# The last attention scores 128 keys instead of 256, in full fp32, and GpSimd adds the rotated query's two parts

### Which function is being tuned?

```python
itok_BxS_0_1023 = jax.random.randint(key, (4, 256), 0, 128, jnp.int32)   # seg_id below

def _L3_xattn_ref(q, kv, seg_id, ...):          # H, HD, KVC, QC, R, LOOKBACK = 16, 128, 64, 96, 64, 8
    kv_c = kv @ W_kvc
    q_c = q @ W_dq
    q_nope = (q_c @ W_uq).reshape(b, lq, H, HD).transpose(0, 2, 1, 3)
    q_rope = (q_c @ W_qr).reshape(b, lq, H, R).transpose(0, 2, 1, 3)
    k_nope = (kv_c @ W_uk).reshape(b, lk, H, HD)
    v = (kv_c @ W_uv).reshape(b, lk, H, HD)
    k_rope = kv_c @ W_kr
    q_rope, k_rope = _rope(q_rope, lq), _rope(k_rope, lk)
    scores = (einsum('bhqd,bkhd->bhqk', q_nope, k_nope) + einsum('bhqr,bkr->bhqk', q_rope, k_rope)) * scale
    good = (k_ids <= seg_id[:, :, None]) & (k_ids >= seg_id[:, :, None] - LOOKBACK)
    attn = softmax(where(good[:, None, :, :], scores, NEG), axis=-1)
    return einsum('bhqk,bkhd->bqhd', attn, v).reshape(b, lq, H * HD) @ W_o
```

### What was edited?

A batch's queries now meet its first 128 keys alone. Keys, scores, probabilities, values and the output matrix are kept in fp32 without a high and a low part, and one matmul takes the place of three. `Segments` tests whether a segment number is outside 0 to 127; its result joins the test that picks the branch `few`. The other branch computes everything again with the wide functions of before (`keys_wide`, `l3p_wide`, `l3x_wide`). The sum of the query's cosine and sine products moves from VectorE to GpSimd. The order of TensorE's work in a step changes: it turns a whole step's probabilities at once, then makes the query, then the scores. The core of the diff:

```diff
 NONE = 8 * 1024
+NEAR, BAD = 128, 1024.0
...
     m.Bwh, m.Bwl = [a("Bw" + n, [P, 8, 256], F32R) for n in "hl"]
+    a = Room(nc, fifth)
+    m.Q6 = [a(f"Q6{i}", [P, 2, 256]) for i in range(2)]
+    m.qs6 = [a(f"qs6{i}", [P, 256]) for i in range(2)]
+    m.sc6n = [a(f"sc6n{i}", [P, 4, 128]) for i in range(3)]
+    m.p6n = [a(f"p6n{i}", [P, 4, 128]) for i in range(5)]
+    m.mn6n, m.su6n, m.ri6n = [[a(f"{n}6n{i}", [P, 4]) for i in range(5)] for n in ("mn", "su", "ri")]
+    m.pt6n = [a(f"pt6n{i}", [P, 2, 256]) for i in range(3)]
+    m.op6 = [a(f"op6{i}", [P, 256]) for i in range(2)]
     a = Room(nc, fifth)
...
+class Segments:
+    def __init__(self, nc, m, sig):
+        self.nc, self.m = nc, m
+        self.seg = sig("segment", 4)
+        self.turned, m.segments_checked = self.seg.at(2), self.seg.at(4)
+
+    def vector(self):
+        V, m, seg = self.nc.vector, self.m, self.seg
+        V.wait_ge(*m.ld_seg.at(16))
+        V.tensor_copy(m.segf[:], m.seg[:]).then_inc(seg.sem, 1)
+        V.wait_ge(*seg.at(1))
+        V.tensor_scalar(m.segf[:], m.segf[:], -1.0, 4.0, ALU.mult, ALU.add).then_inc(seg.sem, 1)
+        V.wait_ge(*seg.at(2))
+        V.tensor_scalar(m.bad[:, 0, :], m.segf[:], 4.0 - (NEAR - 1), BAD, ALU.is_lt, ALU.mult).then_inc(seg.sem, 1)
+        V.tensor_scalar(m.bad[:, 1, :], m.segf[:], 4.0, BAD, ALU.is_gt, ALU.mult).then_inc(seg.sem, 1)
+
...
+def keys(nc, io, m, sig):
...
+    def tensor(k):
+        if k == 3:
+            T.wait_ge(*m.w6l.at(1))
+            for c in range(2):
+                i = mm3(T, B[1][:], m.kvch[:, c, :], m.kvcl[:, c, :], m.CTh[:, :, c, near], m.CTl[:, :, c, near],
+                        c == 0, c == 1)
+            i.then_inc(lat.sem, 1)
+        if k in (5, 6):
+            if k == 5:
+                T.wait_ge(*kv.at(1))
+            else:
+                T.wait_ge(*turned.at(1))
+            T.matmul(B[1][:], m.krf[:, k - 5, :], m.KL[low, :], start=True, stop=True).then_inc(rope.sem, 1)
+        if k == 9:
+            T.wait_ge(*turned.at(2))
+            for t in range(4):
+                i = T.transpose(B[1][:, t * 64:t * 64 + 64], m.KL[low, t * NEAR:t * NEAR + NEAR], m.ident[low, low])
+            i.then_inc(rows.sem, 1)
+        if k == 10:
+            T.wait_ge(*m.ahead[1024].hd.at(2 * NT))
+            T.wait_ge(*m.uqld.at(32))
+            for q in range(2):
+                m.tensor_absorb(q)
+            T.wait_ge(*m.uvld.at(32))
+            for q in range(2):
+                m.tensor_join(q)
...
+    def scalar(k):
+        if k == 4:
+            A.wait_ge(*m.tabld.at(80))
+            A.wait_ge(*seg.turned)
+        if 4 <= k < 12:
+            A.activation(m.nm6[:, k - 4, near], m.iota[:, near], ACT.Square, bias=m.segf[:, k - 4:k - 3]).then_inc(
+                square.sem, 1)
+        if k == 5:
+            A.copy(m.dqh[:], m.dqf[:]).then_inc(m.w6h.sem, 1)
+            A.wait_ge(*m.qrld.at(16))
+            A.copy(m.QSh[:], m.qrf[:, 1, :]).then_inc(m.qrh.sem, 1)
+        if k == 4:
+            A.wait_ge(*lat.at(1))
+            A.copy(m.KL[:], B[1][:]).then_inc(kv.sem, 1)
+
...
+        V.tensor_scalar(m.nm6[:, :, near], m.nm6[:, :, near], 20.0, FAR, ALU.is_gt, ALU.mult).then_inc(m.window.sem, 1)
...
+    def gpsimd(k):
...
+        if k == 8:
+            G.wait_ge(*turned.at(2))
+            G.tensor_tensor(m.KR[:], m.tk[0][:], m.tk[1][:], ALU.add).then_inc(added.sem, 1)
+
...
+def l3p(nc, io, m, sig):
...
+    def scalar_join(q):
+        A.wait_ge(*bo.at(q + 1))
+        A.copy(m.Bw[:, 2 * q:2 * q + 2, :], B[join_bank(q)][:].rearrange("p (m n) -> p m n", m=2)).then_inc(
+            m.joined.sem, 1)
+
...
+    def vector():
+        norm.vector_stats(7, prev(7))
+        norm.vector_var(3)
+        vector_absorbed(0)
+        norm.vector_apply(3)
+        vector_absorbed(1)
+        vector_compress(0)
+        norm.vector_low(2)
+        norm.vector_low(3)
+        m.first_query["vector"]()
+        vector_compress(1)
+
...
+def l3x(nc, io, m, sig):
...
+    def tensor_score(k):
+        w = slice(k // 8 * NEAR, k // 8 * NEAR + NEAR)
+        T.wait_ge(*qlh.at(k + 1))
+        T.wait_ge(*qa.at(k + 1))
+        if k == 0:
+            T.wait_ge(*m.keys_done)
+            T.wait_ge(*m.joined.at(4))
+        else:
+            T.wait_ge(*mn.at(2 * k))
+        for h in range(2):
+            c = slice(h * 128, h * 128 + 128)
+            for j, K in enumerate((m.KR, m.KL)):
+                for s in range(2):
+                    r = slice(64 * s, 64 * s + 64)
+                    i = T.matmul(B[2 + s][:, c], m.Q6[k % 2][r, j, c], K[r, w], start=(j == 0), stop=(j == 1))
+        i.then_inc(sc.sem, 1)
+
+    def tensor_turn(k):
+        T.wait_ge(*pn.at(k + 1))
+        if k >= 2:
+            T.wait_ge(*pt.at(k - 1))
+        for i in range(4):
+            r = T.transpose(B[4 + k % 2][:, i * 128:i * 128 + 128], m.p6n[k % 5][:, i, :], m.ident[:])
+        r.then_inc(tr.sem, 1)
+
+    def tensor_out(k):
+        T.wait_ge(*pt.at(k + 1))
+        if k == 0:
+            T.wait_ge(*m.rows_done.at(1))
+        else:
+            T.wait_ge(*oh.at(k))
+        for s in range(2):
+            i = T.matmul(B[6][64 * s:64 * s + 64, 0:256], m.KC[:, k // 8, :], m.pt6n[k % 3][:, s, :], start=True,
+                         stop=True, tile_position=(0, 64 * s))
+        i.then_inc(pv.sem, 1)
+
+    def tensor_y(k):
+        g, p = divmod(k, 8)
+        T.wait_ge(*oh.at(k + 1))
+        if p == 0 and g:
+            T.wait_ge(*x.at(2 * g))
+        for h in range(2):
+            i = T.matmul(B[7][:, h * 256:h * 256 + 256], m.op6[k % 2][:, h * 128:h * 128 + 128], m.Bw[:, p, :],
+                         start=(p == 0 and h == 0), stop=(p == 7 and h == 1), skip_group_check=True)
+        i.then_inc(y.sem, 1)
...
+    def scalar_query(q):
+        A.wait_ge(*qlat.at(q + 1))
+        A.copy(m.Q6[q % 2][:, 1, :], B[1][:, 0:256]).then_inc(qlh.sem, 1)
+
+    def scalar_exp(q, s):
+        A.wait_ge(*mn.at(2 * q + s + 1))
+        for i in (2 * s, 2 * s + 1):
+            a = A.activation(m.p6n[q % 5][:, i, :], m.sc6n[q % 3][:, i, :], ACT.Exp, bias=m.mn6n[q % 5][:, i:i + 1],
+                             scale=-1.0, accum_out=m.su6n[q % 5][:, i:i + 1])
+        a.then_inc(ex.sem, 1)
+
...
+    def vector_query(q):
+        j = q % 2
+        rope = m.Q6[j][:, 0, :]
+        V.wait_ge(*qp.at(q + 1))
+        V.tensor_tensor(m.qs6[j][:], B[0][:, 256:512], m.sint[:], ALU.mult).then_inc(qs.sem, 1)
+        V.tensor_tensor(rope, B[0][:, 0:256], m.cosa[:], ALU.mult).then_inc(qf.sem, 1)
+
+    def gpsimd_query(q):
+        rope = m.Q6[q % 2][:, 0, :]
+        G.wait_ge(*qf.at(q + 1))
+        G.tensor_tensor(rope, rope, m.qs6[q % 2][:], ALU.add).then_inc(qa.sem, 1)
+
+    m.first_query = {"tensor": lambda: tensor_query(0), "scalar": lambda: scalar_query(0),
+                     "vector": lambda: vector_query(0), "gpsimd": lambda: gpsimd_query(0)}
+
+    def vector_masked(q):
+        V.wait_ge(*sc.at(q + 1))
+        for s in range(2):
+            for h in range(2):
+                v = V.tensor_tensor_reduce(
+                    out=m.sc6n[q % 3][:, 2 * s + h, :], in0=B[2 + s][:, h * 128:h * 128 + 128],
+                    in1=m.nm6[:, 2 * (q // 8) + h, 0:NEAR], scale=-SC6, scalar=3.0e38, op0=ALU.add, op1=ALU.min,
+                    accum_out=m.mn6n[q % 5][:, 2 * s + h:2 * s + h + 1])
+            v.then_inc(mn.sem, 1)
+
...
+    def gpsimd():
+        r.gpsimd_small()
+        for k in range(72):
+            if 5 <= k < 69 and k % 2:
+                q = (k - 5) // 2
+                G.wait_ge(*ri.at(q + 1))
+                for i in range(4):
+                    p = m.p6n[q % 5][:, i, :]
+                    a = G.tensor_scalar(p, p, m.ri6n[q % 5][:, i:i + 1], 1.0, ALU.mult, ALU.mult)
+                a.then_inc(pn.sem, 1)
+            if 0 < k < 64 and k % 2 == 0:
+                gpsimd_query(k // 2)
...
-                         stop=(t == NT - 1))
-        i.then_inc(self.total.sem, 1)
+            T.matmul(bank[0:1, 0:64], m.oneb[:, 0:1], m.mk7[:, t * 64:t * 64 + 64], start=(t == 0),
+                     stop=(t == NT - 1))
+        T.wait_ge(*m.segments_checked)
+        T.matmul(bank[0:1, 64:64 + 2 * NT], m.ones[:, 0:1], m.bad.rearrange("p a t -> p (a t)"), start=True,
+                 stop=True).then_inc(self.total.sem, 1)
...
 def program(nc, io, ctx):
...
-            if engine in stage:
-                stage[engine]()
+    m.slots_used = True
+    stages(nc, io, m, sig, keys, l3p, l3x)
     for engine in (nc.scalar, nc.gpsimd, nc.tensor, nc.sync, nc.vector):
         engine.wait_ge(*m.fit.at(1))
     fit = nc.values_load(m.fit7[0:1, 0:1], min_val=0, max_val=1)
-    value = dict(sig.value)
+    value = reached(dict(sig.value))
     with nc.If(fit == 1):
         for part in few(nc, io, m, sig).values():
             part()
     sig.value = {name: value.get(name, 0) for name in sig.sems}
     with nc.Else():
```

(272 more changed lines are left out.)

111 lines of the change are left out of this document (100 added, 11 removed).

### What did one profiled run look like?

How to read it: one execution, slowest core, us unless ns; L and a number is a source line. 1 busy time by engine, 2 the same in 40 slices (tenths; PEclk the granted TensorE clock), 3 DMA queues, 4 the chain that set the end, 5 groups by cost and what they waited for, 6 DMA issues and landing times.

```text
span 781.8 us, 15378 instructions
## 1 busy us (share of the span) xinstructions
PE 672.2 (86%) x5436; PEld 555.6 (71%) x5436; DVE 590.3 (76%) x1657; ACT 483.3 (62%) x1234; POOL 404.5 (52%) x534
## 2 busy tenths in 40 slices
PE   5999969867899899899998998976868988898794
PEld 3887867644689556688877777754658978898762
DVE  6775479898757798887779979775668877787557
ACT  4543567849554597678766666653135878887620
POOL 3454756965400354345534756756701656665654
PEclk9999968999899999999999999999878999999898
DMA  8995012200100410292000111323442877777293
GB/s 331 319 267 199 2 49 79 86 1 1 44 1 1 160 44 1 68 366 70 2 1 18 61 47 40 106 103 133 141 165 73 284 247 266 267 253 265 76 361 148
DMA packets 47541, 100.55 MB, mean 129 GB/s; under 512 B 7365, under 2 KB 27926, under 8 KB 45956
## 3 DMA queue, kind: packets, MB, share of 16 engines
q1 hardware_dynamic: 40212, 82.33, 31.3%
q0 software_dynamic: 7248, 17.18, 6.0%
HBM read 60.04 MB, written 43.12 MB: 132 GB/s over the span
## 4 chain that ended last, share of the span: by engine, by line
PE 44%; DVE 30%; ACT 10%; POOL 7%; issue 6%; another core or an unknown queue 2%; DMA 1%; SPq 0%; DVEq 0%; POOLq 0%; ACTq 0%
PE bank L320 10%; PE bank L322 8%; PE bank L321 8%; PE bank L1951 4%; PE bank L2688 3%; DVE sc L2073 3%; PE bank L1975 2%; DVE X L2503 1%; ACT p L988 1%; PE bank L1962 1%; DVE st L346 1%; POOL hl L793 1%; POOL rs L360 1%; POOL slots_in L2366 1%
## 5 line engine op out<-in xcount | busy, mean ns | idle before, releaser
L2899 POOL DMA_INDIRECT rows_out<-ye,di x87 | 93.6, 1075 | 65.1 <-ACT ye L2776 38.3
L2136 POOL TENSOR_SCALAR p<-p,ri 128x256 f32<-128x256 f32 x128 | 64.1, 513 | 80.9 <-DVE ri L2100 79.8
L2031 ACT ACTIVATE p<-sc,mn 128x256 f32<-128x256 f32 x128 | 64.2, 503 | 47.0 <-DVE mn L2073 45.6
L2366 POOL DMA_INDIRECT slots_in<-row,si x64 | 65.5, 1024 | 20.5 <-issue 15.3
L320 PE MATMUL bank<-x7h,w7h 128*96 128x192 f32 x232 | 63.2, 273 | 11.7 <-DVE h L2843 6.5
L320 PE MATMUL bank<-w7h,h7h 96*128 96x256 f32 x164 | 51.1, 312 | 20.6 <-DVE h7l L2479 16.1
L321 PE MATMUL bank<-x7l,w7h 128*96 128x192 f32 x232 | 59.5, 256 | 0.2
L322 PE MATMUL bank<-x7h,w7l 128*96 128x192 f32 x232 | 59.3, 256 | 0.0
L360 POOL TENSOR_TENSOR rs<-ve,neghalf 128x2 f32<-128x2 f32 x32 | 23.2, 726 | 58.1 <-DVE ve L354 57.8
L2193 DVE TENSOR_TENSOR w7l<-w7f,w7h 128x640 fp32r<-128x640 f32 x60 | 49.2, 820 | 4.1 <-issue 1.9
L320 PEld LDWEIGHTS bank<-w7h,h7h 96*128 96x128 f32 x164 | 33.1, 202 | 26.3 <-DVE h7l L2479 19.7
(11 more groups left out here) (450 smaller groups left out, 2743.4 us busy)
## 6 DMA issues: line engine op xcount, KB each, us to landing
w7f<-in_w SPq DMA_DIRECT2D x64, 320.0 KB
xe<-slots_in SPq DMA_DIRECT2D x29, 432.0 KB
slots_in<-zt SPq DMA_DIRECT2D x7, 1728.0 KB, 18.7
rows_out<-zt SPq DMA_DIRECT2D x8, 1024.0 KB, 10.5
rw<-rows_out SPq DMA_DIRECT2D x4, 2048.0 KB
w0raw<-in_w SPq DMA_DIRECT2D x3, 768.0 KB
wo<-in_w_o SPq DMA_DIRECT2D x1, 2048.0 KB
raw<-in_w SPq DMA_DIRECT2D x2, 704.0 KB
```

The source lines that it names most:

```text
L2031: a = A.activation(m.p6[k2 % 5][:, s, :], m.sc6[k2 % 3][:, s, :], ACT.Exp, bias=m.mn6[k2 % 5][:, s:s + 1], scale=-1.0, accum_out=m.su6[k2 ...
L2136: i = G.tensor_scalar(m.p6[j][:, s, :], m.p6[j][:, s, :], m.ri6[j][:, s:s + 1], 1.0, ALU.mult, ALU.mult)
L2366: G.indirect_dma_start(out=m.buf_in, out_offset=bass.IndirectOffsetOnAxis(ap=m.si7[:, t, j:j + 1], axis=0), in_=m.row7[:, t, :], in_offset ...
L2899: G.indirect_dma_start(out=m.buf_out, out_offset=bass.IndirectOffsetOnAxis(ap=m.di7[:, q:q + 1], axis=0), in_=m.ye7[q % NY][:], in_offset= ...
```

### What were the times without the change?

| what | value |
|---|---|
| time, median of 3 runs | 791.41 us (784.69 to 795.41) |
| the profiled execution's own time | 783.55 us |
| its span | 781.8 us |
| busy PE, DVE, ACT, POOL | 672.2 (86%), 590.3 (76%), 483.3 (62%), 404.5 (52%) us |
| chain that ended last, by engine | PE 44%, DVE 30%, ACT 10%, POOL 7%, issue 6% |
| stretch 340 to 360 us: busy PE, DVE, ACT, POOL | 20.00, 16.05, 16.87, 9.99 us of 20 |
| stretch 480 to 500 us: the same | 19.00, 19.09, 13.60, 15.29 us of 20 |
| granted TensorE clock from 340 to 540 us | 1.00 |

### What happened to the run time?

Run time went down by 3.0%.

The changed kernel takes 765.35 us (median of 10 runs, 760.08 to 768.18) against 788.56 us before in the same comparison; the ratio is 0.970 with a 95% interval of 0.966 to 0.974. Its profiled execution took 761.52 us and has a span of 759.8 us, 22.0 us less than the span before.

The account below looks back on a forecast made before the run. A loop through the engines was to bound the last attention stage: 10 steps at 4.2 us and 21 at 5.4 make 155 us, 35 less than about 190; with 5 us saved ahead, 751 us, between 732 and 774.

Parts of the forecast that it names:

- the loop through the engines: Last attention stage: matmuls, transposes, VectorE products, GpSimd's add, normalisations and handovers set the pace at 4.2 us a step.
- the sum: Last attention stage: 10 steps at 4.2 us and 21 at 5.4 us make 155 us, 35 us less than before.
- the first steps of the kernel before: Last attention stage before the change: ten steps priced at 5.51 us each, a pace read over seven query steps.
- the last 21 steps: Last attention stage, where scatters run: each step takes 5.4 us, the 4.2 us loop with GpSimd's scatters in it.
- 1.25 scatters of 1.05 us: Last attention stage: GpSimd puts this many scatters into each step's loop, raising it from 4.2 to 5.4 us.
- allowance of 0.4 us for handovers: Last attention stage: time for engines to hand work to one another, 0.4 us of the 4.2 us step.
- TensorE was put at under 4 us: Last attention stage: TensorE's own need per step after the change, under 4 us, below the 4.2 us loop.
- ten steps: Last attention stage: the steps counted at the faster pace, 5.51 us each before and 4.2 us each after.
- The preparation: Ahead of the last attention stage: join's subtractions leave the chain (2.4 us), key work shrinks; 5 us taken in all.
- The experts' part: Behind the last attention stage: the experts stay as they are, with no change in time.
- The other side: Last attention stage: GpSimd gains nothing, all in series, 7.6 us a step, kernel 798 us; slower given 0.03.

### Why was the prediction partly right?

The kernel became 3.0% faster (0.966 to 0.974), 788.56 to 765.35 us, where 751 us, 5% less, had been forecast. The direction held, and the loop through the engines that was to set the pace did so in the steps without router work. But the sum left most of the router's work out of the later steps, and it priced the first steps of the kernel before too high. A step is the work on one pair of heads; the last attention has 32, counted from 0.

**The main cause of the measured outcome.** The gain stayed small because GpSimd, which was given the add, sets the pace of the steps in which it also scatters rows. TensorE's work in a step shrank, and the step without router work fell from 5.51 to 4.42 us. But GpSimd normalises the probabilities and scatters rows too, and with the add it runs all of this in one fixed order inside the loop that leads from the transposes through the next query and back to the next transposes. In the eight steps from step 16 on, where scatters run, a step fell only from 6.46 to 6.34 us. With the normalisations moved from GpSimd to VectorE, these eight steps took 42.50 us instead of 50.71 us and the kernel 749.47 us; with the scatters moved behind the steps they took 42.35 us; with the add back on VectorE 46.73 us; with the add done twice 55.73 us and the kernel 785.12 us. There the step follows what GpSimd is given, in both directions. That is not the whole of it: without the scatters such a step still took 5.29 us, 0.87 us above 4.42 us, with the router's other work between the steps.

**The term that was wrong.** The prediction put each of the last 21 steps at 5.4 us: the loop at 4.2 us, and in it 1.25 scatters of 1.05 us. (Its own terms add up to 4.14 and 5.45 us.) The eight steps with scatters measured 6.34 us, and the 20 steps from step 11 on 121.3/20 = 6.06 us. What the sum had at nothing, without a reason, is the rest of the router's work, although the 6.42 us that it took for such a step before contained it. In the changed kernel the five steps from step 11 to 16 have router work and no scatters yet, and took 5.46 us each; the eight steps from step 16 on took 5.29 us with the scatters moved away. So this work cost some 0.9 to 1.0 us a step, and those five steps came near 5.4 us by luck. They follow GpSimd less than the others: 5.67 us with the add done twice and 5.06 us with the normalisations on VectorE, but 5.62 us with the add on VectorE; the granted clock was 0.94 in the first and the last of these three and 1.00 otherwise. What sets their pace stays open.

The scatters themselves cost about what the sum had: taking them away brought 1.05 us a step, where it had added 1.2 us. That too was in part luck. The eight steps hold 16 scatters, two a step and not 1.25, in ones and twos with 0.17 to 0.30 us of issue before each, and about half of their time was hidden; in one step GpSimd worked almost without a gap on three of them, the add and the normalisations, in 5.85 us from one group of transposes to the next. Over the 20 steps from step 11 on, the change brought 127.0 - 121.3 = 5.7 us, where the sum had 21 us for 21 such steps.

**The clock.** Behind some of these waits TensorE's granted clock fell, to 0.66 in the mean of one window of 10 us and to 0.50, the lower of its two levels (1.2 GHz), inside it; with the scatters moved away it was 1.00 there. So the fall was a consequence of the scatters' waits. It was not free: in a step at the lower level it took 2.43 us from the transposes to the query's first product, and 1.41 us in a step at 1.00. How much of the scatters' 1.05 us it makes up is not shown.

**The loop without router work**, put at 4.2 us, measured 4.42 us. From the transposes to the first product it took 1.41 us (put at 1.1 us), for the two products 0.84 us (0.82), for the add 0.71 us (0.62) and for four normalisations 1.42 us (1.2). An allowance of 0.4 us for handovers, of which 0.05 us was seen as such, made up for most of what these terms lacked. That this loop sets the pace was right: doubling the add lengthened the step by 0.70 us. TensorE was put at under 4 us; with the add back on VectorE the step was 4.29 us, and the profile shows TensorE busy without a gap there, so it was hardly faster than the loop, if at all. From the first product to step 11 the change brought 53.9 - 45.6 = 8.3 us, where 13 us had been counted for ten steps. The changed kernel's eleven steps took 4.14 us each there, close to the forecast; but the kernel before took 4.90 us each and not 5.51 us, because its first steps were shorter than the later ones from which the 5.51 us had been read.

**Ahead of and behind the stage.** The preparation was put at 5 us and measured 3.5 us (55.2 to 51.7 us from the cast of the segment numbers to the first product). The experts' part stayed the same, as said: 253.7 and 254.2 us from the last addition of the attention to the end. Not in the sum were 4.4 us between the last query product and that addition.

**The other side** of the forecast, that GpSimd gains nothing and runs in series with everything, 7.6 us a step, did not come. But it named the engine that does set the pace where scatters run, and with 6.34 us in such a step the kernel lay nearly half way from the forecast 5.4 us to it.

### What carries over to other kernels?

When a change makes the leading engine's step shorter, draw the loop of handovers through the other engines again, with everything that each of them runs in between in its fixed order, and not only the instructions that belong to the loop. Price all the foreign work that stays between the steps: here the router's work still cost 0.87 us a step when its scatters were gone. An engine at 77% busy (7.72 of 10 us here) can set the pace all the same, because its work stands in a row with others' in the loop. Work that another engine waits for behind the stage, like these scatters, can't be put off to make room: moved behind the steps, the scatters made the wait there 68.29 us instead of 12.08 us, where they had cost 1.05 us a step.

### What did the runs show of the hardware?

VectorE and GpSimd lengthened each other's instructions. In the changed kernel the add on GpSimd mostly takes 0.72 or 0.73 us, but 1.10 us where it starts beside VectorE's equality test, and the VectorE product that starts meanwhile takes 1.10 us too (timeline):

```profile
391.99 0.68 DVE L2912 TENSOR_TENSOR eq<-sl,row 128x512 f32<-128x512 f32 x1
...
392.16 1.10 POOL L2308 TENSOR_TENSOR Q<-Q,qs 128x256 f32<-128x256 f32 x1 [3.22 <-DVE Q L2303]
...
392.71 1.10 DVE L2915 TENSOR_TENSOR eq<-eq,ex 128x512 f32<-128x512 f32 x1
```

With the add on VectorE, and GpSimd idle, the same two router instructions took 0.69 us each:

```profile
398.91 0.69 DVE L2912 TENSOR_TENSOR eq<-sl,row 128x512 f32<-128x512 f32 x1
...
399.63 0.69 DVE L2915 TENSOR_TENSOR eq<-eq,ex 128x512 f32<-128x512 f32 x1
```

The Trainium skill's page "SBUF — State Buffer", section "Who interferes with whom", says that a VectorE instruction with two inputs in SBUF contends with a GpSimd instruction that reads SBUF, and that the one that comes second is blocked while the first holds the shared ports. These instructions have two SBUF inputs each, and this trace agrees: the add starts 0.51 us before the test ends and the product 0.55 us before the add ends, and each grew by about 0.4 us, somewhat less than these overlaps.

The normalisations were no fixed price on VectorE either. Four of them took 0.87 or 1.36 us in the timeline of the kernel that has them there:

```profile
407.58 1.36 DVE L2341 TENSOR_SCALAR p6n<-p6n,ri6n 128x128 f32<-128x128 f32 x4
...
413.59 0.87 DVE L2341 TENSOR_SCALAR p6n<-p6n,ri6n 128x128 f32<-128x128 f32 x4
```

The slow group overlaps the add on GpSimd, and the scatter behind it, which starts at 408.42 us. GpSimd was not idle beside the fast group either: it ran an operation on two columns from 413.56 us on, for 0.75 us. So it is not shown what makes the difference. The add beside the slow group:

```profile
407.51 0.74 POOL L2308 TENSOR_TENSOR Q<-Q,qs 128x256 f32<-128x256 f32 x1
```
